# Key matmuls moved into the middle of the channel loop, and ScalarE's squares and scales of the second norm taken apart

## The chip, the cores and the metric

The kernel runs on all 8 NeuronCores of one Trainium2 chip. Each core works on two of the 16 sequences, with no exchange between cores. The metric is the device time of the slowest core, in microseconds (us).

## What is computed

The input x is 16 sequences of 2048 tokens with 1024 channels. Two layers follow each other, and each has the form x = x + layernorm(layer(layernorm(x))). The change touches the first half of layer one only:

```
h = rmsnorm(x)                                     # 1024 channels
local = causal depthwise conv of h, 7 taps
decay = clip(sigmoid(h @ Wdecay), 0.05, 0.95); gate = sigmoid(h @ Wgate)
state = two running scans over time of decay and gate*h, times state_scale
k = h @ Wk (1024 -> 256);  mem = (k @ M.T) @ Wmem * mem_scale
mixed = x + concat(local, state, mem) @ Wc + bc
h2 = rmsnorm(mixed);  out = mixed + (silu(h2 @ Wg) * (h2 @ Wup)) @ Wdown
```

Layer two is a mixture of eight experts (two for each token) with a shared expert. It is untouched.

## The kernel before, in words

**Stages.** A core first runs the mixer (up to and with h2) over NB = 8 blocks of 512 tokens, four for each of its sequences, then the feed-forward part over the same 8 blocks, then the experts. Every engine has its program written out by hand; engines meet only at semaphores, and each engine takes its instructions in the order written.

**One mixer block F on TensorE.** The channel loop runs over c = 0..7. Channel group c has 8 matmuls with Wdecay and 8 with Wgate (line 836) into PSUM banks 0 and 1 for even c, 2 and 3 for odd c. After each odd c, `conv(F, c // 2)` (line 818) makes the local convolution of two channel groups in banks 4 and 5. After c = 7 the key product h @ Wk follows: 16 matmuls (line 846) into banks 0 and 1. Then comes the combination (line 869): for each of four token tiles tt, 36 matmuls into banks 4 and 5 (even tt) or 6 and 7 (odd tt), with the rows of `locT` first, then `kT`, then `stT`. Between tiles 2 and 3 `turn_x(F + 1)` (line 767) transposes the normed rows `hn` of the next block. In block 0 `fold_memory` (lines 791 and 800) stands ahead of the combination and folds M, Wmem and the memory part of Wc into one matrix `YV`.

**ScalarE in the same block.** For each c it takes two sigmoids out of PSUM (lines 1511 and 1513, into `dk` and `gt`; the first waits until the scan of channel c - 2 is done), for odd c two copies `locT` (line 1517), for c >= 2 the scaled state `stT` of c - 2 (line 1481). After the loop come the copies `kT` (line 1522), `stT` of channels 6 and 7, the norm of the next block's four tiles (`normed`, line 1463), and the second norm of this block's tiles (`normed2`): a square with a row sum (line 1491), a wait for GpSimd's inverse root `R2c` (lines 647 and 649), and a scale (line 1493). `take_x(F + 1)` (line 1472), which brings the transposed rows into `hT`, stands behind the second norm of tile 0; the second norms of tiles 1, 2 and 3 stand behind `take_x`, ahead of the sigmoids of the next block.

**VectorE** runs `decay` for each c (lines 1151 to 1164: clip, product, scan, product, scan), then the statistics of the next block's rows (`row_stats`), then for each tile the residual and, once the combination of that tile is done, `mixed` (line 1199); at tile 1 `block_stats` waits for GpSimd's inverse roots of the next block and makes what `normed` needs (NMSc, line 1144).

**GpSimd** issues, in blocks 1 to 5, five DMAs each (the last of them four) that cast feed-forward weights from float32 to bf16 in HBM (`cast_chunk`, lines 609 and 613), then makes the next block's inverse roots (`block_rstd`, lines 629 to 633), then the `R2c` of the four tiles of this block. So the casts of block F stand behind the `R2c` of the last tile of block F - 1, and `block_rstd(F + 1)` stands behind the casts.

**SyncE** stores `mixed` of the four tiles, loads x for the block after next once `h2` of a tile is ready, and stores `h2`.

Of the kernel before, what the change touches and what calls it, by code (L numbers as in the profile page):

```python
# [15 lines left out]
P = 128  # L16
# [3 lines left out]
DC = D // P  # L20
HC = P // 2
FT = 512
NF = T // FT
NTILE = T // P
TPF = FT // P
# [4 lines left out]
HP = 8  # L30
NT = NSEQ * NTILE
# [69 lines left out]
def build():  # L101
# [49 lines left out]
    with es:  # L151
# [46 lines left out]
        WkV = ab.take("WkV", [P, DC, DM], BF16)  # L198
# [8 lines left out]
        hT = ab.take("hT", [P, DC, HP + FT], BF16)  # L207
# [5 lines left out]
        kT = ab.take("kT", [P, 2, FT], BF16)  # L213
# [81 lines left out]
        def bank(b):  # L295
            return pp[b // 2][:, (b % 2) * FT:(b % 2 + 1) * FT]
# [26 lines left out]
        wk_in = sem("wk_in"); wmem_in = sem("wmem_in"); wc_in = sem("wc_in")  # L323
# [6 lines left out]
        k_acc = sem("k_acc"); kT_ready = sem("kT_ready")  # L330
# [428 lines left out]
        def tensor_program(pe):  # L759
            w = Waits(pe)  # L760
# [21 lines left out]
            def fold_memory():  # L782
# [20 lines left out]
                        i.then_inc(Y_acc, 1)  # L803
                w.wait_ge(Y_ready, 4)

            def conv(F, q):

                if q:
                    w.wait_ge(loc_ready, F * DC + 2 * q)
                elif F > 0:  # L810
                    w.wait_ge(mixed_ready, 2 * TPF * F)
                w.wait_ge(halo_ready, F + 1)
                w.wait_ge(diag_ready, q + 1 if F == 0 else 4)
                for s in range(7):
                    for r in range(2):
                        for j in range(2):
                            c = 2 * q + j
                            i = pe.matmul(bank(4 + r)[HC * j:HC * (j + 1)], diags[HC * r:HC * (r + 1), c * 7 + 6 - s],
                                          hT[HC * r:HC * (r + 1), c, HP - s:HP + FT - s], start=(s == 0), stop=(s == 6))
                            if s == 6:  # L820
                                i.then_inc(conv_acc, 1)
# [5 lines left out]
            for F in range(NB):  # L827
                w.wait_ge(hT_ready, DC * (F + 1))
                for c in range(DC):
                    N = F * DC + c  # L830
                    if c >= 2:
                        w.wait_ge(sig_ready, 2 * (N - 1))
                    for wv, b0 in ((WdV, 2 * (c % 2)), (WgV, 2 * (c % 2) + 1)):
                        w.wait_ge(wz_in[b0 % 2], 16)
                        for kc in range(DC):
                            i = pe.matmul(bank(b0), wv[:, kc, c * P:(c + 1) * P], hT[:, kc, HP:HP + FT],  # L836
                                          start=(kc == 0), stop=(kc == DC - 1))
                        i.then_inc(zz_acc, 1)
                    if c % 2:
                        conv(F, c // 2)  # L840
                if F == 0:
                    w.wait_ge(wk_in, 16)
                for j in range(2):
                    w.wait_ge(sig_ready, 2 * (F * DC + 7))
                    for kc in range(DC):
                        i = pe.matmul(bank(j), WkV[:, kc, j * P:(j + 1) * P], hT[:, kc, HP:HP + FT],
                                      start=(kc == 0), stop=(kc == DC - 1))
                    i.then_inc(k_acc, 1)
                if F == 0:
                    fold_memory()  # L850
                    w.wait_ge(wc_in, 16 * 9)
                for tt in range(TPF):
                    G = F * TPF + tt
                    pt = pairs[tt % 2]
                    if tt == 0:
                        w.wait_ge(loc_ready, DC * (F + 1))
                        w.wait_ge(kT_ready, 2 * (F + 1))
                    elif G >= 2:
                        w.wait_ge(mixed_ready, 2 * (G - 1))
                    for kc in range(18):  # L860
                        if kc < 8:
                            lhs, rhs = locT[:, kc, tt * P:(tt + 1) * P], Wc1V[:, kc]
                        elif kc < 10:
                            lhs, rhs = kT[:, kc - 8, tt * P:(tt + 1) * P], YV[:, kc - 8]
                        else:
                            w.wait_ge(st_ready, F * DC + kc - 9)
                            lhs, rhs = stT[:, kc - 10, tt * P:(tt + 1) * P], Wc2V[:, kc - 10]
                        for hh in range(2):
                            i = pe.matmul(half(pt, hh), lhs, half(rhs, hh), start=(kc == 0), stop=(kc == 17))  # L869
                            if kc == 17:  # L870
                                i.then_inc(comb_acc, 1)
                    if tt == 2 and F + 1 < NB:
                        turn_x(F + 1)
# [36 lines left out]
            for b in range(NB):  # L910
# [4 lines left out]
                for fc in range(FC):  # L915
# [5 lines left out]
                    for kind in range(2):  # L921
# [3 lines left out]
                        for kc in range(DC):  # L925
                            i = pe.matmul(bank(2 * (fc % 2) + kind), wv[:, kc, (fc % 4) * P:(fc % 4 + 1) * P],  # L926
                                          src[:, kc, :], start=(kc == 0), stop=(kc == DC - 1))
# [7 lines left out]
                for dh in range(2):  # L935
                    for q in range(4):
# [4 lines left out]
                        for tt in range(TPF):  # L941
# [4 lines left out]
                            for fc in range(8):  # L946
                                i = pe.matmul(bank(4 + tt), gT[:, 8 * q + fc, tt * P:(tt + 1) * P], wv[:, fc, :],  # L947
                                              start=(q == 0 and fc == 0), stop=(q == 3 and fc == 7))
# [127 lines left out]
            for n in range(NJ):  # L1076
# [16 lines left out]
                if SUM_AT <= n < SUM_AT + 2 * NTILE and n % 2 == SUM_AT % 2:  # L1093
                    i = (n - SUM_AT) // 2
# [356 lines left out]
        def scalar_program(s):  # L1451
            w = Waits(s)
# [22 lines left out]
            def scaled_state(F, c):  # L1475
                N = F * DC + c
                w.wait_ge(scan_ready, N + 1)
                w.wait_ge(consts_in, 16 * 12)
                if F > 0:
                    w.wait_ge(comb_acc, 2 * TPF * F)  # L1480
                s.activation(stT[:, c], st_f[c % 2][:], AF.Identity, scale=sscol[:]).then_inc(st_ready, 1)

            def normed2(G):
                for hh in range(2):
                    w.wait_ge(mixed_ready, 2 * G + hh + 1)
                F, tt = G // TPF, G % TPF
                if F > 0:
                    w.wait_ge(h2_out[tt], 16 * F)
                elif tt == 0:
                    w.wait_ge(Y_acc, 4)  # L1490
                s.activation(h2[:, tt], xr[:, G % 8], AF.Square, accum_out=SQc[:, G:G + 1]).then_inc(sq_ready, 1)
                w.wait_ge(r2_ready, G + 1)
                s.activation(h2[:, tt], xr[:, G % 8], AF.Identity, scale=R2c[:, G:G + 1]).then_inc(h2_ready, 1)

# [9 lines left out]
            for F in range(NB):  # L1504
                for c in range(DC):
                    N = F * DC + c
                    z = c % 2
                    if N >= 2:
                        w.wait_ge(scan_ready, N - 1)
                    w.wait_ge(zz_acc, 2 * N + 1)  # L1510
                    s.activation(dk[z][:, 1:], bank(2 * z), AF.Sigmoid, bias=bd_c[:, c:c + 1]).then_inc(sig_ready, 1)
                    w.wait_ge(zz_acc, 2 * N + 2)
                    s.activation(gt[z][:], bank(2 * z + 1), AF.Sigmoid, bias=bg_c[:, c:c + 1]).then_inc(sig_ready, 1)
                    if z:
                        w.wait_ge(conv_acc, 2 * (N + 1))
                        for r in range(2):
                            s.copy(locT[:, c - 1 + r], bank(4 + r)).then_inc(loc_ready, 1)
                    if c >= 2:
                        scaled_state(F, c - 2)
                for j in range(2):  # L1520
                    w.wait_ge(k_acc, 2 * F + j + 1)
                    s.copy(kT[:, j], bank(j)).then_inc(kT_ready, 1)  # L1522
                scaled_state(F, 6)
                if F == 0:
                    for p in range(4):
                        w.wait_ge(XT_acc, p + 1)
                        s.copy(XT[:, 2 * p:2 * p + 2, :].rearrange("p a b -> p (a b)"),
                               bank((2, 3, 0, 1)[p])).then_inc(XT_ready, 1)
                    for p in range(4):
                        w.wait_ge(Y_acc, p + 1)  # L1530
                        s.activation(half(YV[:, p // 2], p % 2), bank(4 + p), AF.Identity,
                                     scale=mscol[:]).then_inc(Y_ready, 1)
                scaled_state(F, 7)
                if F + 1 < NB:
                    normed(F + 1)
                normed2(F * TPF)
                if F + 1 < NB:
                    take_x(F + 1)
                for tt in range(1, TPF):
                    normed2(F * TPF + tt)  # L1540


            def take_xn(b, c):
# [177 lines left out]
```

## Time and profile before

| | |
|---|---|
| median of 3 runs | 2632.24 us (2628.56 to 2666.71) |
| profiled execution, its own time | 2616.33 us |
| its span, slowest core (core 3) | 2614.8 us |
| spans of the eight cores | 2598.1 to 2614.8 us |
| TensorE busy | 2457.5 us, 94% of the span |
| mixer blocks 0 to 7 on core 3 | 46.3 to 662.9 us |
| a mixer block on core 3 | 75 to 78 us (block 0: 84.5 us) |

The page shows TensorE almost never idle, so time can come only from its few idle stretches, from stretches in which its clock is at half, or from work taken away. The lines are those of the slowest core, core 3. "Idle before" is the time that an engine stood still just ahead of a group of instructions, and what ended it stands behind it. Ends of matmuls are modelled, so consecutive rows of TensorE overlap by about 0.2 us.

### The profile page before, as it was taken

To read this page: it belongs to the slowest core of one execution; us is meant where nothing else is said; L and a number is where in the kernel's file an instruction comes from. 1 tells how busy PE (TensorE), PEld (TensorE's weight loads), DVE (VectorE), ACT (ScalarE), POOL (GpSimd) and SP (SyncE) were. 2 spreads that over 40 slices of the span, in tenths; PEclk is the share of its full clock that TensorE was granted. 3 is DMA by queue.
4 is the path that set the end of the run, shared out by engine and by line. 5 is a ranking of instruction groups with operands and counts; after the bars stand their busy time and mean duration, and the time that the engine had idled before them with its cause. 6 is when DMAs were issued, how large, how long until landed. Compare 5 with 4: busy or idle time off the path is not lost.

```text
span 2614.8 us, 37693 instructions; the slowest of 8 cores (2598.1 to 2614.8 us)
## 1 busy us (share of the span) xinstructions
PE 2457.5 (94%) x13098; PEld 1133.1 (43%) x13098; DVE 1100.5 (42%) x1773; ACT 738.0 (28%) x1182; POOL 455.1 (17%) x711
## 2 busy tenths in 40 slices
PE   3999999999999999999999999999999899999974
PEld 1444444444444444444444444444444355444421
DVE  3577666676221413315133242441332232145558
ACT  2544545544210111201102011011120344444422
POOL 2011111110100201101102011010110144444423
PEclk9999999999999999999999999999999999999986
DMA  9597987604863795996978978885674744579988
GB/s 188 96 144 132 152 144 146 126 31 136 199 197 145 242 240 194 250 222 209 233 220 245 205 238 218 232 272 214 234 266 178 257 145 158 174 251 303 284 266 296
DMA packets 186372, 528.42 MB, mean 202 GB/s; under 512 B 50631, under 2 KB 94279, under 8 KB 157520
## 3 DMA queue, kind: packets, MB, share of 16 engines
q1 hardware_dynamic: 99328, 355.09, 42.2%
q0 software_dynamic: 85424, 168.69, 31.1%
q8 instruction: 113, 1.85, 0.3%
q10 hardware_dynamic: 1440, 2.24, 0.2%
q14 instruction: 67, 0.55, 0.1%
HBM read 463.41 MB, written 161.48 MB: 239 GB/s over the span
## 4 chain that ended last, share of the span: by engine, by line
PE 78%; DVE 7%; DMA 6%; issue 4%; ACT 3%; SPq 1%; POOL 1%; DVEq 0%; another core or an unknown queue 0%; ACTq 0%; POOLq 0%
PE pp L926 33%; PE pp L947 17%; PE pp L869 10%; PE pp L1060 4%; PE pp L1036 4%; PE pp L836 3%; DVE cd L1154 2%; DVE st_f L1161 2%; PE pp L974 1%; DMA xo<-y 1%; DMA xoL<-y 1%; PE pp L1018 1%; PE pp L767 1%; DMA xs<-scr_xnT 1%; DVE gt L1152 1%
## 5 line engine op out<-in xcount | busy, mean ns | idle before, releaser
L926 PE MATMUL pp<-h2Tin,ring 128*128 128x512 bf16 x4096 | 890.0, 380 | 5.8 <-DVE h2Tin L1238 3.7
L926 PEld LDWEIGHTS pp<-h2Tin,ring 128*128 128x128 bf16 x4096 | 401.0, 98 | 490.3 <-issue 11.6
L1562 ACT ACTIVATE slu<-pp 128x512 f32<-128x512 f32 x256 | 152.9, 597 | 1038.2 <-PE pp L926 1038.2
L947 PE MATMUL pp<-ring,gT 128*128 128x512 bf16 x2048 | 443.4, 379 | 0.0
L1371 DVE TENSOR_TENSOR gT<-slu,pp 128x512 bf16<-128x512 f32 x256 | 176.0, 688 | 556.4 <-PE pp L926 546.7
L947 PEld LDWEIGHTS pp<-ring,gT 128*128 128x128 bf16 x2048 | 199.8, 98 | 239.8
L1385 DVE TENSOR_TENSOR zb<-zb,pp 128x512 f32<-128x512 f32 x64 | 44.0, 688 | 374.4 <-PE pp L947 374.4
L683 POOL TENSOR_SCALAR rz<-mvz 128x1 f32<-128x1 f32 x32 | 7.1, 221 | 910.0 <-DVE mvz L1213 909.9
L1060 PE MATMUL pp<-page,hgT 128*128 x624 | 149.3, 383 | 9.5 <-ACT yev L1605 7.4
L1036 PE MATMUL pp<-page,xgT 128*128 x624 | 150.6, 385 | 0.0
L869 PE MATMUL pp<-Wc1V,locT 128*128 128x512 bf16 x512 | 126.9, 405 | 20.1 <-ACT kT L1522 19.0
L836 PE MATMUL pp<-hT,WdV 128*128 128x512 bf16 x512 | 122.6, 383 | 4.6 <-ACT hT L1472 2.6
L1402 DVE COPY xgT<-pp 128x1024 bf16<-128x1024 bf16 x78 | 53.8, 690 | 165.7 <-PE pp L1018 162.7
L836 PE MATMUL pp<-hT,WgV 128*128 128x512 bf16 x512 | 120.9, 379 | 0.0
L732 POOL DMA_INDIRECT scr_y<-yev,DST x76 | 87.3, 1149 | 191.5 <-ACT yev L1605 165.4
L869 PE MATMUL pp<-Wc2V,stT 128*128 128x512 bf16 x512 | 115.7, 379 | 0.0
L1060 PEld LDWEIGHTS pp<-page,hgT 128*128 128x128 bf16 x624 | 61.5, 99 | 86.4 <-issue 18.6
L1199 DVE SCALAR_TENSOR_TENSOR xr<-pp,NMRc,xr 128x512 f32<-128x512 f32 x64 | 45.1, 746 | 111.5 <-PE pp L869 110.4
L869 PEld LDWEIGHTS pp<-Wc1V,locT 128*128 128x128 bf16 x512 | 51.9, 103 | 89.3 <-issue 38.8
L1036 PEld LDWEIGHTS pp<-page,xgT 128*128 128x128 bf16 x624 | 61.7, 99 | 66.3 <-issue 4.2
L673 POOL DMA_INDIRECT xg<-scr_xn,TOK x78 | 76.5, 981 | 54.4 <-PE pp L1018 33.2
L1605 ACT COPY yev<-pp 128x512 f32<-128x512 f32 x152 | 82.2, 598 | 12.8 <-DMA scr_y<-yev,DST 12.8
(204 smaller groups left out, 2474.4 us busy)
## 6 DMA issues: line engine op xcount, KB each, us to landing
ring<-scr_w SPq DMA_DIRECT2D x192, 1024.0 KB, 7.8
xr<-x SPq DMA_DIRECT2D x32, 512.0 KB, 7.6
scr_mix<-xr SPq DMA_DIRECT2D x32, 512.0 KB, 3.2
zb<-scr_mix POOLq DMA_DIRECT2D x32, 512.0 KB, 13.3
xb<-x POOLq DMA_DIRECT2D x32, 512.0 KB, 9.7
scr_e<-W POOLq DMA_DIRECT2D x16, 1024.0 KB, 58.1
y<-zb POOLq DMA_DIRECT2D x32, 512.0 KB, 6.3
page<-scr_e SPq DMA_DIRECT2D x16, 1024.0 KB, 11.1
```

What stands on the lines that cost most here:

```text
L673: pool.indirect_dma_start(out=xg[n % NXG][:], out_offset=None, in_=scr_xn[s], in_offset=bass.IndirectOffsetOnAxis(ap=TOK[s][:, n % TJ:n % ...
L732: pool.indirect_dma_start(out=scr_y[s], out_offset=bass.IndirectOffsetOnAxis(ap=DST[s][:, n % TJ:n % TJ + 1], axis=0), in_=result(n), in_o ...
L836: i = pe.matmul(bank(b0), wv[:, kc, c * P:(c + 1) * P], hT[:, kc, HP:HP + FT], start=(kc == 0), stop=(kc == DC - 1))
L869: i = pe.matmul(half(pt, hh), lhs, half(rhs, hh), start=(kc == 0), stop=(kc == 17))
L926: i = pe.matmul(bank(2 * (fc % 2) + kind), wv[:, kc, (fc % 4) * P:(fc % 4 + 1) * P], src[:, kc, :], start=(kc == 0), stop=(kc == DC - 1))
L947: i = pe.matmul(bank(4 + tt), gT[:, 8 * q + fc, tt * P:(tt + 1) * P], wv[:, fc, :], start=(q == 0 and fc == 0), stop=(q == 3 and fc == 7))
L1036: i = pe.matmul(bank(1), xgT[n % 2][:, kc, :], page[kc][:, bass.ds(v * H, H)], start=False, stop=(kc == DC - 1))
L1060: i = pe.matmul(half(pp[2], hh), hgT[:, hc, :], page[8 + 2 * hc + hh][:, bass.ds(v * FT, FT)], start=(hc == 0), stop=(hc == 3))
L1371: v.tensor_mul(gT[:, fc, :], slu[fc % 2][:], bank(2 * (fc % 2) + 1)).then_inc(ff_ready, 1)
L1402: v.tensor_copy(xgT[n % 2][:].rearrange("p c n -> p (c n)"), bank(0).bitcast(BF16)).then_inc(xgT_ready, 1)
L1562: s.activation(slu[fc % 2][:], bank(2 * (fc % 2)), AF.Silu).then_inc(silu_ready, 1)
L1605: s.copy(half(result(n), hh), half(pp[2], hh)).then_inc(y_copied, 1)
```

## The change

The key product moves from behind the channel loop to the place between channels 3 and 4, and writes banks 6 and 7 in place of 0 and 1. ScalarE copies it there, behind `locT` of c = 3. The second norm is split into `square` and `scale`. The square of tile 0 now stands ahead of the next block's `normed`; the square of tile 1 ahead of `take_x`; the square and scale of tile 3 go into the next block, behind the sigmoids of c = 0. GpSimd's, VectorE's and SyncE's programs are not edited.

```diff
--- before.py
+++ after.py
@@ -803,6 +803,18 @@
                         i.then_inc(Y_acc, 1)
                 w.wait_ge(Y_ready, 4)
 
+            def keys(F):
+
+                if F == 0:
+                    w.wait_ge(wk_in, 16)
+                else:
+                    w.wait_ge(mixed_ready, 2 * TPF * F)
+                for j in range(2):
+                    for kc in range(DC):
+                        i = pe.matmul(bank(6 + j), WkV[:, kc, j * P:(j + 1) * P], hT[:, kc, HP:HP + FT],
+                                      start=(kc == 0), stop=(kc == DC - 1))
+                    i.then_inc(k_acc, 1)
+
             def conv(F, q):
 
                 if q:
@@ -838,14 +850,8 @@
                         i.then_inc(zz_acc, 1)
                     if c % 2:
                         conv(F, c // 2)
-                if F == 0:
-                    w.wait_ge(wk_in, 16)
-                for j in range(2):
-                    w.wait_ge(sig_ready, 2 * (F * DC + 7))
-                    for kc in range(DC):
-                        i = pe.matmul(bank(j), WkV[:, kc, j * P:(j + 1) * P], hT[:, kc, HP:HP + FT],
-                                      start=(kc == 0), stop=(kc == DC - 1))
-                    i.then_inc(k_acc, 1)
+                    if c == 3:
+                        keys(F)
                 if F == 0:
                     fold_memory()
                     w.wait_ge(wc_in, 16 * 9)
@@ -1480,7 +1486,7 @@
                     w.wait_ge(comb_acc, 2 * TPF * F)
                 s.activation(stT[:, c], st_f[c % 2][:], AF.Identity, scale=sscol[:]).then_inc(st_ready, 1)
 
-            def normed2(G):
+            def square(G):
                 for hh in range(2):
                     w.wait_ge(mixed_ready, 2 * G + hh + 1)
                 F, tt = G // TPF, G % TPF
@@ -1489,6 +1495,9 @@
                 elif tt == 0:
                     w.wait_ge(Y_acc, 4)
                 s.activation(h2[:, tt], xr[:, G % 8], AF.Square, accum_out=SQc[:, G:G + 1]).then_inc(sq_ready, 1)
+
+            def scale(G):
+                tt = G % TPF
                 w.wait_ge(r2_ready, G + 1)
                 s.activation(h2[:, tt], xr[:, G % 8], AF.Identity, scale=R2c[:, G:G + 1]).then_inc(h2_ready, 1)
 
@@ -1511,15 +1520,19 @@
                     s.activation(dk[z][:, 1:], bank(2 * z), AF.Sigmoid, bias=bd_c[:, c:c + 1]).then_inc(sig_ready, 1)
                     w.wait_ge(zz_acc, 2 * N + 2)
                     s.activation(gt[z][:], bank(2 * z + 1), AF.Sigmoid, bias=bg_c[:, c:c + 1]).then_inc(sig_ready, 1)
+                    if F and c == 0:
+                        square(F * TPF - 1)
+                        scale(F * TPF - 1)
                     if z:
                         w.wait_ge(conv_acc, 2 * (N + 1))
                         for r in range(2):
                             s.copy(locT[:, c - 1 + r], bank(4 + r)).then_inc(loc_ready, 1)
+                    if c == 3:
+                        for j in range(2):
+                            w.wait_ge(k_acc, 2 * F + j + 1)
+                            s.copy(kT[:, j], bank(6 + j)).then_inc(kT_ready, 1)
                     if c >= 2:
                         scaled_state(F, c - 2)
-                for j in range(2):
-                    w.wait_ge(k_acc, 2 * F + j + 1)
-                    s.copy(kT[:, j], bank(j)).then_inc(kT_ready, 1)
                 scaled_state(F, 6)
                 if F == 0:
                     for p in range(4):
@@ -1531,13 +1544,18 @@
                         s.activation(half(YV[:, p // 2], p % 2), bank(4 + p), AF.Identity,
                                      scale=mscol[:]).then_inc(Y_ready, 1)
                 scaled_state(F, 7)
+                square(F * TPF)
                 if F + 1 < NB:
                     normed(F + 1)
-                normed2(F * TPF)
+                scale(F * TPF)
+                square(F * TPF + 1)
                 if F + 1 < NB:
                     take_x(F + 1)
-                for tt in range(1, TPF):
-                    normed2(F * TPF + tt)
+                scale(F * TPF + 1)
+                square(F * TPF + 2)
+                scale(F * TPF + 2)
+            square(NT - 1)
+            scale(NT - 1)
 
 
             def take_xn(b, c):
```

## Rows read from the trace of the kernel before

**Rows 1.** The page's first part: busy time of each engine, share of the span, instructions.
```profile
PE 2457.5 (94%) x13098; PEld 1133.1 (43%) x13098; DVE 1100.5 (42%) x1773; ACT 738.0 (28%) x1182; POOL 455.1 (17%) x711
```

**Rows 2.** Waits of TensorE, 100 to 660 us: who for whom, total, times, longest.
```profile
PE pp L869 <- ACT kT L1522: 19.0, 7, 3.5
PE pp L836 <- ACT gt L1513: 2.0, 1, 2.0
```

**Rows 3.** Timeline of TensorE, block 5: start, us, instruction, count, idle before and releaser.
```profile
435.32 1.89 PE L836 MATMUL pp<-hT,WdV 128*128 128x512 bf16 x8
...
468.27 1.71 PE L818 MATMUL pp<-hT,diags 64*64 64x512 bf16 x28
469.91 3.63 PE L846 MATMUL pp<-hT,WkV 128*128 128x512 bf16 x16
476.10 5.17 PE L869 MATMUL pp<-Wc1V,locT 128*128 128x512 bf16 x16 [2.56 <-ACT kT L1522]
...
485.43 3.62 PE L869 MATMUL pp<-Wc1V,locT 128*128 128x512 bf16 x16
...
500.97 1.95 PE L767 MATMUL pp<-eye_b,hn 128*128 128x128 bf16 x32
```

**Rows 4.** Stretches: engines' busy us, then granted clock (PEclk), DMA share, GB/s.
```profile
475.90:479.30 3.40, 3.20 (x8) 1.17 (x9) 3.19 (x5) 0.78 (x2) 0.00 (x0) 0.50 0.96 101
479.30:482.70 3.40, 3.40 (x17) 1.54 (x16) 3.09 (x7) 0.72 (x1) 0.00 (x0) 1.00 1.20 191
...
367.60:371.00 3.40, 3.34 (x16) 1.59 (x17) 3.07 (x5) 2.03 (x4) 1.85 (x3) 1.00 0.99 118
```

**Rows 5.** Timeline of ScalarE, blocks 4 to 5.
```profile
440.54 1.15 ACT L1493 ACTIVATE h<-xr,R2c 128x1024 bf16<-128x1024 f32 x1 [1.19 <-POOL R2c L649]
441.59 0.67 ACT L1511 ACTIVATE dk<-pp,bdcol 128x512 f32<-128x512 f32 x1
...
444.21 1.07 ACT L1517 CAST locT<-pp 128x512 bf16<-128x512 f32 x2 [0.22 <-PE pp L818]
...
474.87 1.09 ACT L1522 CAST kT<-pp 128x512 bf16<-128x512 f32 x2
```

**Rows 6.** Timeline of VectorE, block 5: first and last work of the decays, then statistics.
```profile
442.94 0.43 DVE L1151 TENSOR_SCALAR dk<-dk 128x512 f32<-128x512 f32 x1 [6.16 <-ACT gt L1513]
...
447.82 0.43 DVE L1151 TENSOR_SCALAR dk<-dk 128x512 f32<-128x512 f32 x1
...
481.96 1.28 DVE L1127 BATCH_NORM_STATS2 bns<-xr 128x6 f32<-128x512 f32 x2
```

**Rows 7.** Timeline of TensorE, block 4, channel 2.
```profile
367.66 1.89 PE L836 MATMUL pp<-hT,WdV 128*128 128x512 bf16 x8 [1.99 <-ACT gt L1513]
```

**Rows 8.** Timelines of block 0: VectorE's fifth decay, ScalarE's XT copies, TensorE's second fold.
```profile
71.75 0.43 DVE L1151 TENSOR_SCALAR dk<-dk 128x512 f32<-128x512 f32 x1
87.46 2.05 ACT L1527 CAST XT<-pp 128x512 bf16<-128x512 f32 x4 [0.21 <-PE pp L791]
89.77 7.07 PE L800 MATMUL pp<-Wc3V,XT 128*128 128x512 bf16 x32 [1.09 <-ACT XT L1527]
97.96 3.61 PE L869 MATMUL pp<-Wc1V,locT 128*128 128x512 bf16 x16 [1.13 <-ACT YV L1531]
```

**Rows 9.** Timelines of block 3: GpSimd's last cast, ScalarE's `normed`, TensorE's transposes.
```profile
338.17 0.83 POOL L609 DMA_DIRECT2D scr_w<-Wg  x1 [48.47 <-issue]
342.51 4.64 ACT L1463 ACTIVATE hn<-xr,NMSc,S1c 128x1024 bf16<-128x1024 f32 x4 [13.75 <-DVE NMSc L1144]
347.40 1.95 PE L767 MATMUL pp<-eye_b,hn 128*128 128x128 bf16 x32
```

**Rows 10.** Stretch of block 3 in which the casts move, columns as in rows 4.
```profile
287.00:338.00 51.00, 48.35 (x297) 20.85 (x296) 45.00 (x72) 20.46 (x35) 2.70 (x4) 0.97 0.97 144
```

**Rows 11.** Timeline of GpSimd: the same inverse root without and with VectorE at work.
```profile
348.73 1.62 POOL L649 TENSOR_TENSOR R2c<-SQc,neghalf 128x1 f32<-128x1 f32 x1
...
433.11 0.58 POOL L649 TENSOR_TENSOR R2c<-SQc,neghalf 128x1 f32<-128x1 f32 x1
```

## The prediction, made before the changed kernel had run

> **What bounds the kernel now.** I read the page's first part, then TensorE's waits, then one block engine by engine. TensorE is busy for 94% of the span [rows 1], and no matmul is taken away, so only its gaps and its clock can give time. In mixer blocks 1 to 7 the waits name two things: the combination waits seven times for `kT`, 19.0 us in all, and once, in block 4, channel 2 waits 2.0 us for a sigmoid [rows 2]. Block 5 shows the first of these: key product at 469.91, then 2.56 us of nothing, then the combination [rows 3]. A second loss stands behind it: the first 16 matmuls take 5.17 us, later ones of the same form 3.62 [rows 3], because the granted clock falls to 0.50 (1.2 GHz) for 3.4 us just behind the gap and is back at 1.00 (2.4 GHz) after it [rows 4]. So a block pays about 2.7 us of gap and 1.6 us of clock.
>
> Why is `kT` late? VectorE needs 4.88 us for a channel (447.82 - 442.94 [rows 6]), TensorE (468.27 - 435.32 + 1.64) / 8 = 4.3 us [rows 3]. The decays start late as well: ScalarE scales tile 3 until 441.6 and takes the first sigmoid only then, 6.3 us into the block [rows 5], so decay 0 starts at +7.6 [rows 6] (+ counts from the block's first matmul, 435.32). The sigmoids of channel 7 wait for scan 5, and behind them stand two `locT`, one `stT` and two `kT` copies; the last ends at 475.96 [rows 5].
>
> **The change, part by part (blocks 1 to 7).**
>
> *ScalarE.* Ahead of the sigmoids of c = 0 now stand scale 1, square 2, scale 2; gone from there are square 3, its wait of 1.19 us and a scale of 1.15 [rows 5]. The sigmoid can then follow the matmuls: their first eight end at +1.9, the second eight at +3.6 [rows 3], each sigmoid takes 0.67 [rows 5]: decay 0 starts at about +4.5 in place of +7.6. Square and scale 3 (1.0 + 0.2 + 1.2 wait + 1.15 = 3.5 us) stand between the sigmoids of c = 0 and c = 1, which then end at about +9.2; decay 1 can start at 4.5 + 4.9 = +9.4. That just fits.
>
> *Keys.* The 16 matmuls take 3.45 us (issue to issue) wherever they stand; their wait for `mixed` of the block before is already met by `conv(F, 0)`, so it costs nothing. Channels 4 to 7 come 3.45 us later: their first sigmoids end at +25.2, while decay 3 ends at 4.5 + 4 x 4.88 = +24.0. VectorE idles 1.3 us and then ends its eighth decay at 25.3 + 19.5 = +44.8, before: 481.96 - 435.32 = +46.6 [rows 6]. ScalarE waits for the second key bank until +21.0, so `stT` of channel 1 is done at +22.2; decay 3 needs it at 4.5 + 14.6 + 3.4 = +22.5. Covered, with little to spare.
>
> *The gap ahead of the combination.* What is late next is `locT` of channels 6 and 7: it was under the key product and now lies bare. The last convolution ends at +38.2; 0.22 us until ScalarE starts, 1.07 for the two copies [rows 5], 0.14 back to TensorE (475.96 to 476.10 [rows 3, 5]): 1.4 us. Channel 7's sigmoids end at +37.4, so they are out of the way. Seven gaps: 19.0 - 7 x 1.4 = **9.2 us** gained. Bounds: 7 x 1.0 below, and 19.0 (no gain) above if ScalarE is late again.
>
> *The clock.* No row shows a gap of 1.4 us at this place. The nearest: the gaps of 1.13 us in block 0 and of 1.99 us in block 4 are followed by matmuls at full speed (16 in 3.61 us [rows 8]; clock 1.00 [rows 4, 7]), the gap of 2.56 us by half. 1.4 lies among the first, so I take 7 x 1.6 = **11.2 us**; bounds 0 and 12.
>
> *Block 4.* Its 1.99 us go, as the sigmoids of c = 0 come earlier: **2.0 us**.
>
> *Block 0.* Nothing there waits for a second norm, so decay 0 does not start earlier, but channel 4 comes 3.45 us later: its decay starts at about 72.9 in place of 71.75. `stT` of channel 6 stands ahead of the XT copies on ScalarE, so those end about 1.1 us later (89.5 to 90.6) and the second fold follows [rows 8]. TensorE's gap there grows from 1.09 to about 3.1 us, as the first fold starts 0.9 us earlier, and this is as long as those behind which the clock fell. **Loss 1.1 + 1.6 = 2.7 us**; bounds 0 and 2.8.
>
> *Queues.* SyncE's x load and `h2` stores wait for `h2` of tile 3, which comes at about +8 in place of +6.4; the x rows are wanted 40 us later. GpSimd is the queue that matters: its casts stand behind `R2c` of tile 3 and start at about +6.5 in place of +4.7. In block 3 the fifth cast stands still for 48.47 us, `block_rstd` behind it, and so `normed` ends at 347.15, and the transposes start at 347.40 [rows 9]: there is no slack. TensorE will now be there 1.3 + 1.6 us sooner. Will the cast be let in sooner? Meanwhile the DMA engines are at 0.97 [rows 10]; the work in the queue is the same, and x loads fill the time before the casts. So I keep its end relative to the block and add 0.5 us: block 3 loses its whole gain of 2.9, 0.5, and 1.6 for the clock behind a new gap of 3.4 us. **Loss 5.0 us**; bounds 0 (other cores' casts come early enough) and 7 (the casts as late as they start).
>
> *A rule against the change.* The same inverse root takes 0.58 us beside an idle VectorE and 1.62 us beside a busy one [rows 11]; that of tile 3 moves from the first case into the second, so its wait may be 1.0 us longer and the first four decays with it. The 1.3 us that VectorE idles ahead of decay 4 hide that: nothing in the sum. The Trainium skill, SBUF — State Buffer, "Who interferes with whom", states that a VectorE instruction with two SBUF inputs blocks a GpSimd one that reads SBUF for its whole length. By that rule two waits of up to a scan's length could fall on each tile 3, and the sum would still stand.
>
> **Sum.** 9.2 + 11.2 + 2.0 - 2.7 - 5.0 = 14.7 us. What lies behind the mixer starts from its end and moves with it. 2616.3 - 14.7 = 2601.6 against the profiled execution. That was 15.9 us below the median of the runs shown, so on their scale 2632.2 - 14.7 = **2617 us**.
>
> **Rivals.**
> - *The casts don't bite.* For: the wait in block 3 is a matter of when five megabytes have moved, and block 3 has a gap of its own making only if that stays put. Against: no slack in rows 9. Then 2632 - 19.7 = 2612. Chance 0.25.
> - *The clock falls all the same.* The gap is shorter, but each block still has one behind the convolution. For: every such gap so far fell. Against: rows 4, 7 and 8. 2632 - 14.7 + 11.2 = 2628. Chance 0.12.
> - *VectorE holds the end of the block.* The copies of `stT` 1 and the key copies make ScalarE late, and the combination finds a gap as long as before: 2632 - 2.0 + 2.7 + 2 = 2635. The margins (+22.2 against +22.5, +9.2 against +9.4) speak for it; the later slack of 1.3 us against. Chance 0.08.
> - *Slower: GpSimd's answer for tile 3.* ScalarE now waits for `R2c` between the sigmoids of c = 0 and 1. Each us above 3.1 (1.3 ahead of decay 4, 1.8 ahead of channel 7's second sigmoid) goes into the gap ahead of the combination, in seven blocks. From 4.4 us more than today's 1.19 the gap is as today. At 6 us it is 1.6 us longer than today: 7 x 1.6 = 11 us slower, with blocks 0 and 3 some 2645. Rows 11 show 1.0 us more, not 6. Chance 0.04.
>
> My forecast has 0.51. The range runs from all gains with free casts and a cheap block 0 (2632 - 22 = 2610), less 0.3% for scatter, to the clock that falls all the same with the upper bound in block 3 (2630): **2602 to 2634**. A change of 2% is 53 us, about what a measurement of this kernel tells from none; no case comes near: faster 0.02, same 0.96, slower 0.02.
>
> **What would show it.** Right: `kT` gone from TensorE's waits; gaps of 1.4 us ahead of the combination, released by `locT`, with a clock of 1.00 behind them in blocks 1 to 7; decay 0 at +4.5 and the eighth ended by +45; in block 3 TensorE waiting 3 to 4 us for `hn`; a block of 72 us. Wrong: a clock of 0.50 behind the 1.4 us gaps, waits for `stT`, a first sigmoid of c = 1 that ends after +11, or waits for `hn` outside block 3.

## The result, and the profile of the changed kernel

The changed kernel takes 2610.28 us (median of 5 runs, 2606.37 to 2770.84), beside 2628.56 us for the kernel before on the same chip (5 runs): ratio 0.9922, interval 0.9895 to 0.9949. It is 18 us faster (13 to 28 by the interval), inside the 2% below which the prediction counted a change as none. Two of the five runs, the 2770.84 among them, fell in a slower state, in which the cores of one die show a lower granted clock, and the ratios in this document leave such runs out. On a second chip the ratio was 0.9942 (0.9898 to 0.9986), 2601.49 against 2619.69 us.

First the page of the changed kernel: busy times, and the group of matmuls that starts the combination (out<-in, shapes, count | busy us, mean ns | idle us before, and what ended most of it).

```profile
PE 2450.1 (94%) x13098; PEld 1134.0 (43%) x13098; DVE 1100.0 (42%) x1773; ACT 745.5 (29%) x1182; POOL 458.8 (18%) x711
...
L875 PE MATMUL pp<-Wc1V,locT 128*128 128x512 bf16 x512 | 116.7, 381 | 11.7 <-ACT locT L1529 10.6
```

TensorE does the same 13098 matmuls in 7.4 us less busy time than in [rows 1]. These are two different cores; on core 3 alone the mixer's matmuls take 581.8 us where they took 589.0. The number of matmuls is the same, so this is clock and not work. Then the waits of TensorE from 45 to 660 us, on the slowest core (core 4): who for whom, total, times, longest.

```profile
PE pp L875 <- ACT locT L1529: 10.6, 7, 1.5
PE pp L767 <- ACT hn L1469: 7.2, 1, 7.2
PE pp L932 <- DVE h2Tin L1244: 3.7, 1, 3.7
PE pp L800 <- ACT XT L1540: 2.8, 1, 2.8
PE pp L848 <- ACT hT L1478: 2.6, 1, 2.6
PE pp L875 <- ACT YV L1544: 1.0, 1, 1.0
```

`kT` is gone; in its place stand seven waits of 1.5 us for `locT` (19.0 us then [rows 2], 10.6 now), and the wait for a sigmoid is gone too. New is one wait of 7.2 us for `hn`, in block 3. Block 5 on core 3, the core of the rows of before; the block starts at 432.11. TensorE, ScalarE, VectorE (start, us, instruction, count, idle before and its releaser), then the stretches behind the gap (busy us, granted clock, DMA share, GB/s):

```profile
468.51 1.71 PE L830 MATMUL pp<-hT,diags 64*64 64x512 bf16 x28
471.73 3.61 PE L875 MATMUL pp<-Wc1V,locT 128*128 128x512 bf16 x16 [1.51 <-ACT locT L1529]
```

```profile
434.10 0.69 ACT L1520 ACTIVATE dk<-pp,bdcol 128x512 f32<-128x512 f32 x1 [1.64 <-PE pp L848]
...
439.49 1.15 ACT L1502 ACTIVATE h<-xr,R2c 128x1024 bf16<-128x1024 f32 x1 [1.94 <-POOL R2c L649]
```

```profile
436.62 0.43 DVE L1157 TENSOR_SCALAR dk<-dk 128x512 f32<-128x512 f32 x1 [3.04 <-ACT gt L1522]
...
476.88 1.29 DVE L1133 BATCH_NORM_STATS2 bns<-xr 128x6 f32<-128x512 f32 x2
```

```profile
475.18:478.60 3.42, 3.42 (x17) 1.57 (x16) 3.11 (x8) 0.72 (x1) 0.00 (x0) 1.00 0.96 103
...
432.00:504.00 72.00, 70.49 (x432) 32.32 (x430) 52.20 (x83) 38.70 (x59) 11.99 (x17) 1.00 0.76 132
```

Decay 0 starts at +4.5 (436.62 - 432.11), where it was +7.6 [rows 6], and the eighth decay ends at +44.8. The gap is 1.51 us and the 16 matmuls behind it take 3.61, where 2.56 and 5.17 stood [rows 3]; the clock is 1.00 over the whole block. Block lengths, from a block's first matmul to the first of the next, median of the eight cores, blocks 0 to 6: before 84.7, 75.5, 75.1, 75.6, 75.7, 76.2, 75.4; after 87.1, 72.5, 72.5, **80.6**, 72.5, 72.5, 72.5. The mixer as a whole: 616.4 before, 604.9 after (core 3: 616.6 and 605.9).

Block 3 is the odd one. GpSimd's casts and TensorE's transposes there, core 3 (the block starts at 277.8), and on core 4 the granted clock around the wait:

```profile
285.04 0.89 POOL L609 DMA_DIRECT2D scr_w<-Wg  x1
...
338.07 0.83 POOL L609 DMA_DIRECT2D scr_w<-Wg  x1 [49.55 <-issue]
```

```profile
347.30 3.57 PE L767 MATMUL pp<-eye_b,hn 128*128 128x128 bf16 x32 [6.41 <-ACT hn L1469]
```

```profile
350.20:353.60 3.40, 3.38 (x33) 3.40 (x34) 0.36 (x1) 3.40 (x6) 0.81 (x2) 0.50 0.70 255
353.60:357.00 3.40, 3.40 (x14) 1.36 (x13) 0.00 (x0) 3.40 (x7) 0.00 (x0) 0.70 0.02 6
357.00:360.40 3.40, 3.40 (x17) 1.54 (x16) 0.00 (x0) 2.21 (x4) 0.79 (x2) 1.00 0.00 0
```

The transposes start at 347.30, almost the time of before (347.40 [rows 9]), but the block began 3.6 us earlier. The fifth cast was let in at +60.3 where it was +56.8: the casts start 2.4 us later in the block (+7.2 for +4.8) and the last one is held 1.1 us longer (49.55 for 48.47 [rows 9]). The cores differ, though. The casts start at +7.2 on all eight, and the fifth is held for 44.0 to 50.6 us, so that block 3 takes between 73.6 us (core 0, with a wait for `hn` of 0.9 us) and 82.9. Core 0's fifth cast, in a block that starts at 276.6:

```profile
331.31 0.83 POOL L609 DMA_DIRECT2D scr_w<-Wg  x1 [44.03 <-issue]
```

### The profile page after: what moved, and what is told of

Same layout as the page of the kernel before. It is cut to its first block, busy times and chain, and to the rows that moved or that the text cites. A ratio compares the mean times of both kernels' runs of the same rounds, so it can differ in the third digit from the quotient of the medians.

```text
span 2608.7 us, 37685 instructions; the slowest of 8 cores (2587.5 to 2608.7 us)
## 1 busy us (share of the span) xinstructions
PE 2450.1 (94%) x13098; PEld 1134.0 (43%) x13098; DVE 1100.0 (42%) x1773; ACT 745.5 (29%) x1182; POOL 458.8 (18%) x711
## 3 DMA queue, kind: packets, MB, share of 16 engines
q10 hardware_dynamic: 1440, 2.24, 0.2%
## 4 chain that ended last, share of the span: by engine, by line
PE 82%; DMA 5%; issue 5%; DVE 3%; ACT 2%; POOL 1%; SPq 1%; DVEq 0%; POOLq 0%; ACTq 0%
PE pp L932 33%; PE pp L953 17%; PE pp L875 9%; PE pp L848 8%; PE pp L1066 4%; PE pp L1042 3%; DMA scr_y<-yev,DST 3%; PE pp L830 2%; PE pp L980 2%; PE pp L767 1%; PE pp L814 1%; SPq L433 1%; PE pp L1024 1%; DMA xs<-scr_xnT 1%; DVE bns L1425 1%
## 5 line engine op out<-in xcount | busy, mean ns | idle before, releaser
L875 PE MATMUL pp<-Wc1V,locT 128*128 128x512 bf16 x512 | 116.7, 381 | 11.7 <-ACT locT L1529 10.6
L1629 ACT COPY hgT<-pp 128x512 bf16<-128x512 bf16 x78 | 45.6, 585 | 139.6 <-PE pp L1054 118.6
```

## The experiments

The first four kernels (keys alone, norms alone, and the cast versions of the changed kernel and of the norms) ran on one chip under the prediction's theory: each half of the change takes away its share of TensorE's gap, the key product because nothing waits for it at the end any more, the norms because the decays start earlier. When the first of them fell, a second theory took its place, which the later runs test: the blocks before were bound by a **closed loop** through ScalarE, VectorE and GpSimd, and the gap is only where TensorE meets that loop. A closed loop is a chain of work in which each step waits for the one before and the last step starts the first of the next block: a block can't be shorter than the sum of its steps.

**Keys alone.** The kernel before with the key product and its copies at channel 3, and the second norms as they were.

```diff
+                    if c == 3:
+                        keys(F)
```

> The key matmuls alone are moved (as in the change); square and scale of the second norm stay together where they were. Theory A (the gap is set by the last copies that ScalarE makes, and VectorE has slack at the end of the channel loop): decay 0 starts at +7.6 as before, yet the last sigmoid ends at about +38.0 and locT right behind the last convolution, so the gap ahead of the combination is 1.4 to 1.6 us as in the changed kernel, the clock stays at 1.00 behind it, stT of channel 7 costs up to 0.5 us, the 2.0 us in block 4 stay, block 0 loses 2.6 us, block 3 waits 3 to 4 us for hn. Mixer 606 us against 616.6 before and 605.9 after (core 3); kernel 10 us faster than before. Rival B (both halves are needed: with the late first sigmoid ScalarE is late at the end of the loop as well): the gap stays at 2.7 us and the clock falls, mixer about 619 us, kernel 2 us slower than before.

Measured: 2619.77 against 2618.93 us, ratio 1.000 (0.996 to 1.0039); mixer 615.0; blocks 87.1, 73.5, 75.6, 76.5, 74.8, 74.7, 75.0. The gain expected of this half is not there. Waits of TensorE on core 3, then the loop that core 3's VectorE and ScalarE run through in block 5:

```profile
PE pp L875 <- ACT locT L1523: 14.9, 7, 2.4
PE pp L767 <- ACT hn L1469: 3.4, 1, 3.4
```

```profile
445.86 0.43 DVE L1157 TENSOR_SCALAR dk<-dk 128x512 f32<-128x512 f32 x1 [7.90 <-ACT gt L1519]
...
484.91 1.29 DVE L1133 BATCH_NORM_STATS2 bns<-xr 128x6 f32<-128x512 f32 x2
...
520.87 0.43 DVE L1157 TENSOR_SCALAR dk<-dk 128x512 f32<-128x512 f32 x1 [7.29 <-ACT gt L1519]
```

```profile
496.52 4.64 ACT L1469 ACTIVATE hn<-xr,NMSc,S1c 128x1024 bf16<-128x1024 f32 x4 [11.00 <-DVE NMSc L1150]
501.06 1.04 ACT L1497 ACTIVATE h<-xr 128x1024 bf16<-128x1024 f32 x1
...
504.46 4.72 ACT L1478 ACTIVATE hT<-pp,n1w 128x512 bf16<-128x512 bf16 x8
509.02 1.10 ACT L1497 ACTIVATE h<-xr 128x1024 bf16<-128x1024 f32 x1
...
519.52 0.67 ACT L1517 ACTIVATE dk<-pp,bdcol 128x512 f32<-128x512 f32 x1
```

From decay 0 to decay 0 of the next block: eight decays 39.05 (445.86 to 484.91), statistics, inverse roots and `NMSc` 11.61 (to 496.52), `normed` 4.54, norm of tile 0 3.40, `take_x` 4.56, norms of tiles 1 to 3 10.50 (to 519.52), two sigmoids 1.35: 75.01 us. No term of it is the key product. Its matmuls moved, the gap shrank (19.0 to 14.9 us), decay 0 slipped to +9.4, and the block stayed at 75.

**Norms alone.** The kernel before with the squares and scales taken apart as in the change, and the keys left behind the loop.

```diff
+                    if F and c == 0:
+                        square(F * TPF - 1)
+                        scale(F * TPF - 1)
...
+                square(F * TPF)
                 if F + 1 < NB:
                     normed(F + 1)
-                normed2(F * TPF)
+                scale(F * TPF)
+                square(F * TPF + 1)
```

> The second norm alone is taken apart (as in the change); the key matmuls stay behind the channel loop in banks 0 and 1. Theory A: decays start at +4.5, the last channel's sigmoids follow their matmuls, the two key copies follow the key matmuls one by one, and only the second lies bare: gap 0.9 to 1.0 us, clock 1.00, blocks of 72.1 us, block 0 84.5 us as before, block 4's 2.0 us gone, block 3 with the wait for hn of the changed kernel (7 us). Mixer about 601 us on core 3 against 605.9 after; kernel 15 us faster than before. Rival B (the key matmuls have to move for the gap to go): gap 2.7 us and clock 0.50 as before, mixer about 620 us because block 3 still pays.

Measured: 2600.68 against 2618.93 us, ratio 0.9924 (0.9895 to 0.9954); mixer 598.4; block 0 84.6, block 3 79.9 (77.9 to 83.4), the others 71.9. TensorE's row behind the gap in block 5, then its waits, core 3:

```profile
465.54 3.61 PE L869 MATMUL pp<-Wc1V,locT 128*128 128x512 bf16 x16 [0.82 <-ACT kT L1528]
```

```profile
PE pp L767 <- ACT hn L1463: 5.8, 1, 5.8
PE pp L869 <- ACT kT L1528: 5.8, 7, 0.8
```

The norms are the whole gain. With decay 0 at +4.5, `kT` behind the loop costs 0.8 us a block, less than the 1.5 us for `locT` that the moved keys lay bare. In the mixer the key move therefore costs 604.9 - 598.4 = 6.5 us: about 0.6 in each of seven blocks and 2.5 in block 0. (The two kernels with the casts moved, below, have no scatter in block 3 and differ by 596.6 - 590.4 = 6.2 us.) On the whole kernel this difference is not resolved (0.9924 beside 0.9922, from different chips).

**Which part of the norms.** Tile 3's norm moved behind the sigmoids of c = 0, squares and scales otherwise together:

```diff
+                    if F and c == 0:
+                        normed2(F * TPF - 1)
...
-                for tt in range(1, TPF):
+                for tt in range(1, TPF - 1):
                     normed2(F * TPF + tt)
+            normed2(NT - 1)
```

> The kernel before, with one edit: the second norm of a block's tile 3 (square, wait, scale) goes behind the sigmoids of c = 0 of the next block. Theory L (a loop bounds the blocks of the kernel before: eight decays 39.0, statistics to NMSc 11.4, normed 4.9, second norm of tile 0 3.4, take_x 4.8, second norms of tiles 1 to 3 10.1, two sigmoids 1.4, in all 75.0 us, against blocks of 75.2): taking 3.4 us out of it makes it 71.6, below TensorE's own 71.9, so decay 0 starts at +4.5, gap 1.0 us, blocks of 71.9 us as in norms_only; block 3 waits for hn as there (its casts start at +7). Mixer 598 us. Rival M (each us out of the loop counts by itself, and half of the split gives half of its gain): blocks of 73.5 us.

Measured (one counted run): blocks 71.9, decay 0 at +4.5 to +4.9, block 3 81.6, mixer 599.7; 2603.93 us against 2623.02. The loop with the norm of tile 3 taken out is shorter than TensorE's own work, and TensorE bounds the block. The complement, only the squares of tiles 0 and 1 moved ahead of `normed` and `take_x`:

```diff
+                square(F * TPF)
                 if F + 1 < NB:
                     normed(F + 1)
-                normed2(F * TPF)
+                scale(F * TPF)
+                square(F * TPF + 1)
```

> The kernel before, with the other edit alone: the square of tile 0 ahead of normed and the square of tile 1 ahead of take_x; tile 3 stays ahead of the next sigmoids. Theory L: this takes the same 3.4 us out of the loop (a square of 1.2 us and waits of 1.2 us that are then covered), so blocks of 71.9 us too, and the two edits do not add up. GpSimd's casts start at about +2 in place of +4.8, so block 3 waits for hn less than the 5 to 7 us of norms_only: 1 to 4 us. Mixer 592 to 596 us. Rival M: blocks of 73.5 us.

Measured: 2614.51 us against 2623.02; blocks 72.4, decay 0 at +6.4, mixer 601.8. The expectation, 592 to 596 us of mixer and blocks of 71.9, was too good: decay 0 came nearly 2 us later than with tile 3's norm out of the way, and seven waits for `kT` of up to 1.7 us (10.3 in all on core 3) remained. So either part alone opens the loop almost fully. They are two ways to the same gain, not two gains. Block 3 missed its expectation as well. The casts start at +3.8, earlier than the +4.8 to +6.7 of the kernel before, and the fifth is let in at +52.9 to +62.5 all the same: block 3 takes 72.8 to 83.8 us, 78.3 in the median core, and TensorE waits up to 8.3 us for `hn`. Core 4, block 3 from 277.7, GpSimd and TensorE:

```profile
281.51 0.89 POOL L609 DMA_DIRECT2D scr_w<-Wg  x1
...
339.49 0.84 POOL L609 DMA_DIRECT2D scr_w<-Wg  x1 [54.48 <-issue]
```

```profile
348.73 3.57 PE L767 MATMUL pp<-eye_b,hn 128*128 128x128 bf16 x32 [7.69 <-ACT hn L1463]
```

**The casts.** The fifth cast of block 3 is put into block 4 (nothing is left out: 24 casts in all).

```diff
-                    for r in range((F - 1) * 5, min(F * 5, NCH)):
+                    done = (0, 0, 5, 10, 14, 19, NCH, NCH, NCH)
+                    for r in range(done[F], done[F + 1]):
```

Applied to the changed kernel:

> The changed kernel, with the casts of feed-forward weights dealt out as 5, 5, 4, 5, 5 to blocks 1 to 5 in place of 5, 5, 5, 5, 4, so that block 3 issues no fifth one. Theory A (the wait for hn in block 3 comes from the fifth cast, which holds GpSimd's queue until the four before it have moved, with block_rstd behind it): normed in block 3 ends at +61, no wait for hn, block 3 72.5 us in place of 82; the cast that waits is then the first of block 4, when the queue is empty, and costs nothing. Mixer 597 us, kernel 20 us faster than before. Rival C (it is the amount of data in flight that makes GpSimd or VectorE slow in block 3, not the one cast): block 3 stays at 78 us or more, or the wait turns up in block 4 or 5; mixer 602 to 606 us.

Measured: 2600.03 against 2618.93 us, ratio 0.993 (0.9897 to 0.9964); block 3 72.5, mixer 596.6. GpSimd's queue in block 3, core 3:

```profile
287.67 1.13 POOL L609 DMA_DIRECT2D scr_w<-Wup  x1
329.44 1.11 POOL L629 TENSOR_SCALAR ve<-mv 128x4 f32<-128x4 f32 x1 [40.63 <-DVE mv L1138]
```

`block_rstd` now starts at 329.44, when the statistics are ready, and not at 338.97 behind the cast; no wait for `hn` is left on any core. The 9.3 us that block 3 was too long on core 3 (81.8 - 72.5) were the cast's. Applied to the kernel before, as a control:

> The kernel before with the casts dealt out as 5, 5, 4, 5, 5. Theory L: the fifth cast of block 3 was hidden there, the blocks are bound by the loop of 75 us, so blocks of 75 us, block 3 at 75 to 75.5, mixer 615 to 616 us. Rival: the cast was already part of what bound block 3, which then falls to 73 or less.

Measured: 2627.94 against 2623.02 us, one run each; mixer 614.0 where it was 616.4, blocks of 75 as before: the cast was hidden there, as [rows 9] and its transposes without a wait say. Applied to the norms alone:

> norms_only with the casts dealt out 5, 5, 4, 5, 5. Theory A: blocks 1 to 6 of 72.1 us, block 0 84.5 us, no wait for hn: mixer about 591 us on every core, kernel 25 us faster than before and some 7 us faster than the changed kernel. Rival B: as in norms_only, mixer 610 us.

Measured: 2592.08 us (4 runs) against 2618.93, ratio 0.9883 (0.9831 to 0.9935); blocks 1 to 6 71.9, block 0 85.1, mixer 590.4. It is the fastest kernel whose total is settled here.

**Block 0.** The cast kernel, with `stT` of channel 6 put behind the XT copies in block 0, as a test of the term 2.7.

```diff
-                scaled_state(F, 6)
                 if F == 0:
...
+                scaled_state(F, 6)
```

> after_casts with ScalarE's four XT copies of block 0 ahead of stT of channel 6 in place of behind it. Theory: the copies then wait for no scan; TensorE's gap between the two folds falls from 2.8 to about 1.9 us idle, the clock stays up behind it, block 0 takes 85 to 85.5 us in place of 87.1 to 88.3. Rival (block 0 is late for another reason, such as channel 4's later sigmoids): 87 us.

Measured: block 0 86.1 where it was 87.1; 2602.11 us, one run. TensorE's second fold, core 3:

```profile
89.46 8.75 PE L801 MATMUL pp<-Wc3V,XT 128*128 128x512 bf16 x32 [2.24 <-ACT XT L1540]
```

The gap fell from 2.83 to 2.24 us, but the fold still took 8.75 us where [rows 8] has 7.07: the clock still fell. About half of what was expected came.

**The slower rival.** GpSimd's inverse root of tile 3 is made 4 more times, then 9 more (the same value each time), in the cast version of the changed kernel, so that ScalarE's wait grows. GpSimd's casts start later too, but in neither run does TensorE wait for `hn`.

```diff
+                    if G % TPF == TPF - 1 and G < NT - 1:
+                        for _ in range(4):
+                            own.step(pool.tensor_tensor(R2c[:, G:G + 1], SQc[:, G:G + 1], neghalf[:, 0:1], ALU.pow))
+                            own.sync()
```

> after_casts, in which GpSimd repeats the inverse root of each tile 3 four times ahead of the one that ScalarE waits for (the same value each time): ScalarE's wait between the sigmoids of c = 0 and c = 1 grows from 1.94 us by some 4 to 6 us. By the margins of the prediction 3.1 - 0.75 = 2.3 us of it are free and the rest goes into the gap ahead of the combination: for t us more, blocks of 72.5 + (t - 2.3) us, and 1.6 us more if the clock falls: for 5 us 75 to 77 us. Rival (the wait is off the path, later slack takes it up): 72.5 us.

> The same with nine repeats, some 9 to 13 us more. By the margins blocks of 72.5 + (t - 2.3) + 1.6 us: for 11 us some 83 us, mixer 670 us. Rival: well below, 78 us or less, because the decays catch up.

Measured with 4: 2611.27 us against 2612.88 of the kernel before on that chip, one counted run each, blocks 73.9 to 74.4; with 9: 2680.51 us, blocks 78.7 to 79.8, mixer 643.6 in place of the expected 670. Of the 68 us that the run with 9 is longer than the kernel before, the mixer has 27; some 40 stand in the experts' stage of cores 6 and 7, and nothing on record explains them. ScalarE's wait and TensorE's waits (100 to 700 us) with 4, core 3, then the same with 9:

```profile
439.23 1.15 ACT L1507 ACTIVATE h<-xr,R2c 128x1024 bf16<-128x1024 f32 x1 [5.57 <-POOL R2c L654]
...
PE pp L880 <- ACT locT L1534: 10.6, 7, 1.5
PE pp L853 <- ACT gt L1527: 8.3, 7, 1.2
```

```profile
465.45 1.15 ACT L1507 ACTIVATE h<-xr,R2c 128x1024 bf16<-128x1024 f32 x1 [9.03 <-POOL R2c L654]
...
467.90 3.32 PE L853 MATMUL pp<-hT,WdV 128*128 128x512 bf16 x8 [4.65 <-ACT gt L1527]
...
PE pp L853 <- ACT gt L1527: 32.6, 7, 4.7
```

The wait rose by 3.6 and by 7.1 us over the 1.94 of the changed kernel, TensorE's stalls by 1.2 and 4.7: 2.4 us were free both times. With 9 the clock fell behind the gap as well (3.32 us for eight matmuls, elsewhere 1.89), which accounts for most of the rest of the 6.2 to 7.3 us a block. The mixer was shorter than expected because nine roots lengthened the wait by 7.1 us and not by about 11; with 7.1 the expectation's own sum gives 72.5 + 7.1 - 2.3 + 1.6 = 78.9 us a block. The stall does not stand ahead of the combination, whose gap stays at 1.5, but in the loop, where TensorE waits for channel 1's sigmoid to free its banks.

**The last 0.8 us.** Norms and casts, with TensorE's wait for `kT` moved from the head of the combination to the matmuls that read `kT`.

```diff
-                        w.wait_ge(kT_ready, 2 * (F + 1))
...
+                            w.wait_ge(kT_ready, 2 * F + kc - 7)
```

> norms_casts (key matmuls where they were before, second norm taken apart, casts 5, 5, 4, 5, 5), and the combination waits for each half of kT only ahead of the matmuls that read it, eight row groups into tile 0. Theory: the gap of 0.95 us ahead of the combination goes as well, since locT is copied under the key product and kT under the first 16 matmuls: blocks of 71.0 us, TensorE without a wait from block 1 to block 7, mixer 584 us against 590.4; 9 us faster than norms_casts' blocks make it against before, 28 to 32 us faster than before in all (ratio 0.987 to 0.989), some 20 us faster than the changed kernel. Rival (VectorE is next: mixed of tile 0 or stT of channel 7 comes late when TensorE is 1 us earlier): the us turns up as a wait for xr or stT in tile 0 or 2, blocks of 71.9 us.

Measured: mixer 583.2 (expected 584), blocks 70.9, no wait of TensorE in blocks 1 to 7. The total isn't settled: median 2607.33 us against 2619.69, ratio 0.9892 (0.9832 to 0.9953), but the counted runs lie at 2584.07, 2584.78, 2607.33 and 2609.44. In the profiled one, two cores of a die spend 24 us more in the feed-forward part than the others. Core 7, stretches of it (columns as before):

```profile
640.00:790.00 150.00, 150.00 (x573) 62.13 (x572) 23.36 (x39) 17.32 (x29) 0.00 (x0) 0.81 0.65 166
800.00:960.00 160.00, 160.00 (x795) 73.98 (x794) 49.23 (x82) 23.03 (x40) 18.25 (x35) 1.00 0.75 217
```

Cores 0 to 5 have 0.99 or 1.00 in the first of these stretches. Two of the four counted runs have such cores (mean clock 0.969 to 0.972), and none of the nine of the kernel before and the six of the changed kernel on that chip; but one of the changed kernel with its casts moved, on another chip, has two cores at 0.969 and 0.970. So a mixer without gaps is not needed for it. Whether it makes it more likely stays open; four runs don't tell.

**The changed kernel again,** on the same chip as the last:

> The changed kernel itself, on the same chip as norms_casts_kt, for a direct comparison of the two: mixer 605 us, 10 to 18 us faster than before, 15 to 21 us slower than norms_casts_kt.

Measured: 2601.49 us (8 runs) against 2619.69, ratio 0.9942 (0.9898 to 0.9986); mixer 600.8, between 597.4 and 607.7 from core to core, as the length of block 3 depends on when each core's cast is let in. It was expected 15 to 21 us behind norms, casts and `kT`; by the medians it is 6 us ahead, and 17 us behind the two shorter runs of that kernel (2584.07 and 2584.78).

## Why the prediction came out as it did

The time lay in the range, 7 us below the forecast; against the kernel before, 18.3 us were gained where the sum had 14.7. But that agreement is partly luck: the mixer, which is all that the sum speaks of, gave 10.7 us on core 3 and 11.5 in the median core. The other 7 us lie outside the mixer, in stages that the change does not touch, and no run says where (in the run with the norms alone the experts' matmuls span 399 to 417 us, depending on the core). An interval of 13 to 28 us covers both figures.

- **The gap: right.** Seven gaps of 1.5 us, released by `locT`; 19.0 - 10.6 = 8.4 us for 9.2.
- **The clock: right.** It is 1.00 behind all seven gaps. Over all cores of the changed kernel there are 56 such gaps (1.5 to 1.8 us), none followed by half clock. The rival by which it falls all the same is out. Its reason, "every such gap so far fell", holds for core 3, whose rows the prediction read, but not for the chip: over the eight cores of the kernel before, 46 of 56 did.
- **Block 4's 2.0 us: right.** The first sigmoid starts at +2.0, decay 0 at +4.5, and that wait is gone. A block takes 72.5 us for 72.
- **Block 0: right.** 2.6 us on core 3 for 2.7, gap 2.8 for 3.1, and the clock fell behind it.
- **Block 3, the failed term.** Sized at 5.0 us with an upper bound of 7, it measured 9.3 on core 3 (81.8 - 72.5), 8.1 in the median core, and 1.1 to 10.4 over the eight. The step that failed is "I keep its end relative to the block and add 0.5 us". On core 3 the cast was let in 3.5 us later in the block, at 338.07 where it was 338.17 [rows 9]: TensorE came sooner and the cast did not. So the wait was 6.4 us and not 3.4, and the clock, still low for over 5 us behind it, cost 2.9 us and not the 1.6 of a short gap. That is 3.0 + 1.3 = 4.3 us more than the term; core 3's mixer misses the sum by 4.0, as the other terms came out 0.3 us better in all. What sets the end of the held cast stays open. The later start alone does not: with the same start of +7.2 the eight cores' casts were let in between +54.8 and +61.3, and with a start of +3.8 (squares alone) between +52.9 and +62.5. The rival in which the casts don't bite names 2612 us, and the total of 2610 would suit it; the traces rule it out on the slowest cores, though on core 0 it is nearly so.
- **The wait for tile 3's root: right, and hidden.** Tile 3's root took 1.32 us beside a busy VectorE for 0.58 beside an idle one, and ScalarE's wait 1.94 for 1.19: 0.75 us longer where the prediction had "may be 1.0 us longer". The late-root runs show that it was hidden, with 2.4 us to spare. The Trainium skill, SBUF — State Buffer, "Who interferes with whom", states that a VectorE instruction with two SBUF inputs contends with a GpSimd one that reads SBUF, and that the one issued first keeps the shared ports for its whole length. The trace agrees in length, as the root of block 5 begins inside a scan of VectorE's and ends 0.35 us after it (core 3, below); it does not show the ports. The same 0.75 us is part of the 2.4 by which the casts start later.

```profile
438.07 1.32 POOL L649 TENSOR_TENSOR R2c<-SQc,neghalf 128x1 f32<-128x1 f32 x1
...
437.75 1.29 DVE L1160 TENSOR_TENSOR_SCAN cd<-dk,carA,zerosF 128x513 f32<-128x513 f32 x1
```

- **The slower rival: margin right, place wrong.** It was said to be free up to 3.1 us over the old 1.19; measured 2.4 over 1.94, or 3.15. But the stall stands at channel 3, not ahead of the combination. At 9.03 us of wait the mixer is 27 us longer than before the change.
- **What the prediction did not see.** It told the gap's cause through TensorE's neighbours one by one, and gave the key move a part in removing it. The runs show a closed loop of 75.0 us without the key product in it; half of the change has no part in the gain and costs 6.5 us in the mixer. The sum came out near because it was made for both halves together; for the keys alone the same way of counting gave a gain of some 10 us, and there was none.

## What to carry to other kernels

Before a gap is priced, follow the chain backwards until it comes round to itself: if it closes over one block without the instruction to be moved, the block's length is that loop's, and moving the instruction only moves the gap. Run each half of a change alone. When a block is made shorter, look for the queue whose stall was hidden by its old length, and don't assume that the stall gets shorter with the block. Here the time at which the first transfer started did not tell when the last was let in; moving the held one to a block with nothing urgent behind it removed the wait.

## What the runs showed of the hardware

- A gap's length alone does not tell whether the clock falls. Gaps ahead of the combination, blocks 1 to 7 of all cores: none of 56 of about 0.8 us (norms alone) and none of 56 of 1.5 to 1.8 us (changed kernel) was followed by half clock. With keys alone none of 10 below 2.0 us was, and 26 of 46 between 2.0 and 2.9; in the kernel before 46 of 56 between 2.3 and 3.8, and among the ten spared are gaps of 2.8, 3.5 and 3.8 us. A fall cost 1.6 to 1.7 us behind the gaps of 2.2 to 2.6 us and 2.7 to 2.9 behind waits of 6.4 to 7.2. One from keys alone, core 3, with 16 matmuls in 5.30 us:

```profile
477.57 5.30 PE L875 MATMUL pp<-Wc1V,locT 128*128 128x512 bf16 x16 [2.21 <-ACT locT L1523]
```

- A cast DMA that isn't let in holds GpSimd for 49.55 us, and everything behind it; the other four of that block were issued within 3.5 us. With that one moved a block later, no cast stood still in block 3 or 4. One in block 2 and one in block 5 still did, for 24.5 to 29.6 us in the changed kernel, but were let in by +39, with nothing urgent behind them.
- A core's granted clock can be 0.81 on average for 150 us of dense matmuls on two cores while it is 0.99 to 1.00 on the other six (norms, casts and `kT`, 640 to 790 us).
